# Attention turned by DMA, and a new order in linear attention, in an eight-core transformer layer

**Profile.** The page is one execution under the profiler, slowest core; times in us unless marked ns, Lnnn a source line. Parts: engine busy times, 40 slices in busy tenths (PEclk is TensorE's granted clock), DMA queues, the critical chain, the costliest instruction groups (busy, mean ns, idle before and its releaser), DMA issues.

```text
span 2833.3 us, 67642 instructions; the slowest of 8 cores (2817.8 to 2833.3 us)
## 1 busy us (share of the span) xinstructions
PE 2745.1 (97%) x25186; PEld 1479.6 (52%) x25186; DVE 978.1 (35%) x1824; ACT 1594.1 (56%) x1864; POOL 1021.8 (36%) x1121
## 2 busy tenths in 40 slices
PE   4999999999999999999999998999999999999999
PEld 3666666666666665444444444445445444444444
DVE  6222225522222223232222214666666622222221
ACT  5999999988988897132332323444444432222222
POOL 5544445544434453032252212333334432232221
PEclk9999999999999999999999999999999999999999
DMA  5141123122122238554566216233325472554220
GB/s 155 34 71 30 45 62 88 45 82 65 43 73 73 73 78 199 170 125 101 124 126 130 75 57 149 75 98 108 90 75 119 87 171 75 127 117 114 75 77 36
DMA packets 203386, 263.25 MB, mean 93 GB/s; under 512 B 119040, under 2 KB 139584, under 8 KB 203072
## 3 DMA queue, kind: packets, MB, share of 16 engines
q1 hardware_dynamic: 174544, 197.78, 23.9%
q0 software_dynamic: 28528, 61.14, 13.8%
HBM read 211.92 MB, written 67.11 MB: 98 GB/s over the span
## 4 chain that ended last, share of the span: by engine, by line
PE 93%; ACT 2%; issue 2%; DVE 1%; DMA 0%; POOL 0%; SPq 0%; ACTq 0%; another core or an unknown queue 0%; DVEq 0%; POOLq 0%
PE wide L1177 16%; PE wide L1155 16%; PE bank L1072 11%; PE wide L1052 10%; PE wide L1196 8%; PE bank L1018 7%; PE wide L1211 7%; PE bank L1307 4%; PE bank L1022 4%; PE bank L1029 4%; PE bank L1211 4%; ACT af L1807 1%; ACT e_sb L1725 1%; PE bank L1025 1%; PE wide L1242 1%
## 5 line engine op out<-in xcount | busy, mean ns | idle before, releaser
L1725 ACT ACTIVATE e_sb<-wide 128x1024 bf16<-128x1024 f32 x1024 | 972.0, 1036 | 101.9 <-PE wide L1052 79.7
L1155 PE MATMUL wide<-f_xnT,w1s 128*128 128x512 bf16 x2048 | 447.6, 379 | 0.0
L1177 PE MATMUL wide<-h_sb,w2s 128*128 128x512 bf16 x2048 | 445.8, 379 | 0.0
L1733 ACT ACTIVATE h_sb<-wide,b1f 128x512 bf16<-128x512 f32 x256 | 175.7, 687 | 469.2 <-PE wide L1155 468.2
L1072 PE MATMUL bank<-v_h,e_sb 128*128 128x65 bf16 x8192 | 348.4, 194 | 8.3 <-issue 5.0
L1072 PEld LDWEIGHTS bank<-v_h,e_sb 128*128 128x128 bf16 x8192 | 286.2, 98 | 118.6 <-issue 118.0
L1052 PE MATMUL wide<-q_h,k_h 64*128 64x256 bf16 x4096 | 320.4, 273 | 9.4 <-ACT e_sb L1725 7.2
L1155 PEld LDWEIGHTS wide<-f_xnT,w1s 128*128 128x128 bf16 x2048 | 200.1, 98 | 240.6 <-issue 0.5
L1177 PEld LDWEIGHTS wide<-h_sb,w2s 128*128 128x128 bf16 x2048 | 200.4, 98 | 239.9
L1575 DVE SCALAR_TENSOR_TENSOR f_xt<-wide,f_xt 128x512 f32<-128x512 f32 x128 | 88.6, 692 | 561.8 <-PE wide L1196 484.7
L553 POOL TENSOR_TENSOR rt<-rsw,sin_t 128x512 bf16<-128x512 bf16 x126 | 145.3, 1153 | 344.5 <-DMA rsw<-raw 344.5
(11 more groups left out here) (249 smaller groups left out, 3090.9 us busy)
## 6 DMA issues: line engine op xcount, KB each, us to landing
f_xt<-xs SPq DMA_DIRECT2D x64, 512.0 KB, 4.3
x_res<-xin SPq DMA_DIRECT2D x44, 512.0 KB
rsw<-raw SPq DMA_DIRECT2D x512, 32.0 KB, 1.9
xs<-x_res SPq DMA_DIRECT2D x32, 512.0 KB, 3.4
xs<-f_xt SPq DMA_DIRECT2D x32, 512.0 KB, 4.8
b_xt<-xs SPq DMA_DIRECT2D x32, 512.0 KB
xs<-b_xt SPq DMA_DIRECT2D x32, 512.0 KB, 2.9
yout<-f_xt SPq DMA_DIRECT2D x32, 512.0 KB, 5.1
```

Of the source, the lines that this page charges most:

```text
L1155: ins = t.matmul(half[fc % 2], f.w1[s][:, c, fc * 128:(fc + 1) * 128], f.xnT[G % 2][:, c, :], start=(c == 0), stop=(c == NCH - 1))
L1177: ins = t.matmul(half[2 + jc % 2], f.w2[s][fc // 8][:, fc % 8, jc * 128:(jc + 1) * 128], f.h[:, fc, :], start=(fc == 0), stop=(fc == NFC - 1))
L1725: a.activation(e_sb[i % NE][:], wide[i % 3][:].rearrange("p a b -> p (a b)"), AF.Exp, scale=INV_SCALE_A).then_inc(sm["ex"], N("ex", i))
L1733: a.activation(F_[n].h[:, fc, :], half[fc % 2], AF.Gelu, bias=b1f[:, s, fc:fc + 1]).then_inc(sm["hev"], N("hev", (n, G, fc)))
```

**Old kernel.**

| what | before |
|---|---|
| profiled execution | 2834.83 us |
| span of its slowest core | 2833.3 us (cores 2817.8 to 2833.3) |
| granted TensorE clock | 0.994 to 0.997 |
| TensorE busy | 2745.1 us (97%) |
| ScalarE busy | 1594.1 us (56%) |
| VectorE busy | 978.1 us (35%) |
| GpSimd busy | 1021.8 us (36%) |
| chain that ended last | TensorE 93% |
| exponentials of softmax attention, ScalarE | 972.0 us, 1036 ns each, 1024 of them |
| DMA | 263.25 MB, mean 93 GB/s |

**Reference program.**

```python
x = x + softmax_attention(layernorm(x))   # 16 heads of 64, RoPE, out @ Wo.T
x = x + ffn(layernorm(x))
x = x + linear_attention(layernorm(x))    # over batch-major x, below
x = x + ffn(layernorm(x))

# softmax attention, per head
scores = softmax(einsum('bhqd,bhkd->bhqk', rope(q), rope(k)) / sqrt(D))
out = einsum('bhqk,bhkd->bhqd', scores, v)

# linear attention, buckets of 64 tokens
q = softmax(q * scale, axis=-1)
k = elu(k * scale) + 1.0
k_cumsum = cumsum(bk.sum(axis=-2), axis=-2)
context = cumsum(einsum('bhund,bhune->bhude', bk, bv), axis=2)
context = context / (k_cumsum[..., None] + EPS)
context = pad(context, one bucket in front)[:, :, :-1]
attn = einsum('bhund,bhude->bhune', bq, context)

# ffn: a router on the last token picks one of 8 experts for the sequence
h = gelu(hidden @ W1[sel] + b1[sel]);  r = h @ W2[sel] + b2[sel]
out = hidden + 0.3 * (r @ Wo + bo)
```

**Change tried.** In softmax attention the units "tr", "x" and "f" go: SyncE issues a DMA transpose in their place, and readers wait on its semaphore. The other fillers are laid out anew. Of the second sequence's output units 12 in place of 14 stand in the last iteration, and 20 in place of 18 after it. In linear attention the turned queries come by DMA into a new SBUF buffer `qnT`; the order within a tile becomes key sums, query projection, first half of attention, key projection, second half, value projection, output projection. VectorE and ScalarE follow that order. The first two tiles of linear attention are turned at the end of the feed-forward before it.

```diff
...
+    qnT = put(202.25, "qnT", [128, 2, NCH, 128], BF16)
...
         return (15, *range(15))[u // 2] if s == 0 else u // 2
+
+    O_TAILS = {8: "oooo", 9: "oorr", 10: "oero", 11: "oooo", 12: "oooo", 13: "oooo", 14: "oo-o"}
...
-                put_unit(put_unit(put_unit(w, ("k", j, g_), *k), ("v", j, g_), *v), ("q", j, g_), *q)
-
-        if it > 0:
-            put_unit(1 if it < 15 else 12, ("tr", it - 1, 1), 8)
-        put_unit(17, ("tr", it, 0), 8)
...
-        elif it < 6 or it == 14:
...
-        elif it < 8:
-            layout = ("kvqxkxvqxx", "kxvxqxkvxq") if it == 6 else ("xkvxqxkxvxq", "xkxvqxkvq")
...
-        elif it < 14:
-            project((2, 9, 18), (4, 4), (4, 4), (4, 4))
-            for a, w in zip("kvq", (25, 27, 29) if it < 11 else (25, 28, 30)):
-                put_unit(w, (a, j, 3), *((4, 4) if w > 25 or it < 11 else (3, 3, 2)))
...
+        elif it < 15:
+            for g_, tail in enumerate(O_TAILS.get(it, "----")):
+                if tail == "-":
+                    group(8 * g_, g_, three, two, three)
+                elif tail == "r":
...
+                else:
+                    put_unit(group(8 * g_, g_, two, two, two), ("o", 0, placed[0]), *two)
...
         else:
-            for u, w in ((29, 1), (30, 5), (31, 9)):
-                put_unit(w, ("o", 0, u), 3, 3, 2)
-            for k, w in ((2, 4), (3, 8), (0, 14), (1, 16)):
-                put_unit(w, ("f", k), 8)
-            for u in range(14):
-                put_unit(18 + u, ("o", 1, u), 8)
...
+            for w in range(0, 18, 2):
+                put_unit(w, ("o", 0, placed[0]), *two)
+                placed[0] += 1
+            for u in range(12):
+                put_unit(20 + u, ("o", 1, u), 8)
...
+    X_STATS[6 * 32 + 1] = 7
+    X_STATS.update({6 * 32 + 12 + 2 * (tt - 8): tt for tt in range(8, NT)})
+    X_APPLY = {6 * 32 + 7 + 2 * tt: tt for tt in range(NT)}
+    X_TURN = {6 * 32 + 8 + 2 * tt: tt for tt in range(NT)}
+    F_STATS = {14 * 32 + 8: 2, 14 * 32 + 24: 3, 15 * 32 + 9: 0, 15 * 32 + 10: 1}
+    F_APPLY = {15 * 32 + 1: 2, 15 * 32 + 5: 3, 15 * 32 + 12: 0, 15 * 32 + 15: 1}
+    F_TURN = {w + 1: k for w, k in F_APPLY.items()}
...
+    def turn(sy, dst, src, sem, key):
+        sy.dma_start_transpose(dst, src).then_inc(sm[sem], N(sem, key, 16))
...
+    def sp_turn_x(sy, tt):
+
+        if tt % 4 == 0:
+            sy.wait_ge(sm["fmm"], V("fmm", ("q", 7, tt // 4)))
+        sy.wait_ge(sm["lnv"], V("lnv", (0, 1, tt)))
+        turn(sy, xT[tt // 4][:, :, tt % 4 * 128:(tt % 4 + 1) * 128], a_xn[tt % 2][:], f"xt{tt % 4}", tt)
+        if tt + 8 < NT:
+            load_ln(sy, 1, tt + 8)
+
+    def sp_turn_o(sy, it, part):
+
+        if it == 14:
+            sy.wait_ge(sm["fmm"], V("fmm", ("o", 0, (17, 31)[part])))
+        sy.wait_ge(sm["nrm"], V("nrm", (it, 4 * part + 3)))
+        turn(sy, oT[it // NP][it % NP][:, part * 1024:(part + 1) * 1024].rearrange("p (c t) -> p c t", c=NCH),
+             on[part][:].rearrange("p c d -> p (c d)"), f"ot{part}", it)
+
+    def sp_turn_first(sy, k):
+
+        sy.wait_ge(sm["lnv"], V("lnv", (1, k)))
+        turn(sy, F_[1].xnT[0][:, :, k * 128:(k + 1) * 128], a_xn[0][:], f"ft{k}", (1, k))
...
+            if w % 32 == 1 and 0 < it < 15:
+                sp_turn_o(sy, it - 1, 1)
+            if (it, w % 32) == (15, 18):
+                sp_turn_o(sy, 14, 1)
+            if w % 32 == 17 and it < 15 or (it, w % 32) == (15, 18):
+                sp_turn_o(sy, it, 0)
+            if w in X_TURN:
+                sp_turn_x(sy, X_TURN[w])
...
+            if w in F_TURN:
+                sp_turn_first(sy, F_TURN[w])
...
+    def sp_turn_q(sy, n, j):
+
+        sy.wait_ge(sm["qn"], V("qn", (n, j)))
+        if j > 1:
+            sy.wait_ge(sm["qte"], V("qte", (n, j - 2, 1)))
+        turn(sy, qnT[:, j % 2, :, :], qn_[:, j % 2, :], f"qt{j % 2}", (n, j))
...
-        for j in range(4):
-            sp_turn_b(sy, n, j)
+        for j in range(2):
+            sp_turn_q(sy, n, j)
+            sp_turn_b(sy, n, j + 2)
         for k in range(nk):
...
+            if k + 2 < nk:
+                sp_turn_q(sy, n, k + 2)
             if k + 4 < nk:
                 sp_turn_b(sy, n, k + 4)
...
-        if kind == "tr" and lo == 0:
-            t.wait_ge(sm["nrm"], V("nrm", (unit[1], 4 * unit[2] + 3)))
+            if kind == "k" and lo == 0 and j == NP:
+                for i in range(4):
+                    t.wait_ge(sm[f"xt{i}"], V(f"xt{i}", 4 * g_ + i))
+        if kind == "o" and lo == 0:
+            part = o_tile(unit[1], unit[2]) // 8
+            t.wait_ge(sm[f"ot{part}"], V(f"ot{part}", unit[1] * NP + NP - 1))
         if kind == "o" and lo == 0 and unit[2] == 0:
             for hf in range(2):
                 t.wait_ge(sm[f"wo{hf}"], V(f"wo{hf}", 0))
-        if kind in "xf" and lo == 0:
-            t.wait_ge(sm["lnv"], V("lnv", (0, 1, unit[1]) if kind == "x" else (1, unit[1])))
...
-            elif kind == "tr":
-                ins = t.transpose(flip(b)[:, c, :], on[unit[2]][:, c, :], ident[:])
...
-                xn = a_xn[unit[1] % 2 if kind == "x" else 0]
-                ins = t.transpose(flip(b)[:, c, :], xn[:, c * 128:(c + 1) * 128], ident[:])
...
+        def keysums(p):
+
...
+                ins = t.matmul(ks8[:, c, :], kp[:, p % 2, c * 128:(c + 1) * 128], mask2[:],
+                               start=(c == 0), stop=(c == NCH - 1), skip_group_check=True)
...
+            t.wait_ge(sm["aev"], V("aev", (n, p, 1)))
+            if p % NT == 0:
+                t.wait_ge(sm["az"], V("az", (n, p)))
+            for hf in range(2):
+                if p + 1 < nj:
+                    t.wait_ge(sm["kst"], V("kst", (n, p + 1, "out", hf)))
...
+                    ins = t.matmul(half[6 + hf], af[:, p % 2, c, :], x_o[:, c, hf * 512:(hf + 1) * 512],
...
         for j in range(nj + 1):
-            p = j - 1
+            p, step = j - 1, j - NT - 3
+            if p >= 0:
+                keysums(p)
             if j < nj:
                 t.wait_ge(sm[f"bt{j % 2}"], V(f"bt{j % 2}", (n, j)))
                 if j > 0:
                     t.wait_ge(sm["vcp"], V("vcp", (n, j - 1, 1)))
                 proj(j, x_q, "wq", 0, "bq_")
-            if p >= 0:
-                t.wait_ge(sm["qn"], V("qn", (n, p)))
-                if p > 0:
-                    t.wait_ge(sm["qte"], V("qte", (n, p - 1, 1)))
-                pe_flip(t, qn_[:, p % 2, :], 5, "qt", (n, p))
...
-            if j < nj:
-                if j > 1:
-                    t.wait_ge(sm["res"], V("res", (n, j - 2, 1)))
-                proj(j, x_k, "wk", 6, "bk_")
             else:
                 pe_hidden(t, 3, 0, 0)
                 pe_hidden(t, 3, 0, 1)
             if p >= 0:
                 attend(p, 0)
                 context(p, 0)
-
-            step = j - NT - 3
-            if 0 <= step < 4:
-                t.wait_ge(sm["qte"], V("qte", (n, p, 1)))
-                pe_router(t, 3, 0, step, 5)
             if j < nj:
-                t.wait_ge(sm["qsm"], V("qsm", (n, j, "sub")))
-                proj(j, x_v, "wv", 0, "bv_")
+                if j > 1:
+                    t.wait_ge(sm["res"], V("res", (n, j - 2, 1)))
...
             if p >= 0:
                 attend(p, 1)
                 context(p, 1)
...
+            if j < nj:
+                t.wait_ge(sm["qsm"], V("qsm", (n, j, "sub")))
+                proj(j, x_v, "wv", 0, "bv_")
+            else:
                 pe_hidden(t, 3, 0, 4)
                 pe_hidden(t, 3, 0, 5)
             if p >= 0:
-                if j < nj:
-                    t.wait_ge(sm["kst"], V("kst", (n, j, "out")))
-                t.wait_ge(sm["aev"], V("aev", (n, p, 1)))
...
+                output(p)
...
         v.wait_ge(sm["pv"], V("pv", it * NTL + 8 * G + 7))
+        if G % 4 == 0 and it > 0:
+            v.wait_ge(sm[f"ot{G // 4}"], V(f"ot{G // 4}", it - 1))
...
-        elif kind == "tr":
-            s, hp = unit[1] // NP, unit[1] % NP
-            ins = v.tensor_copy(oT[s][hp][:, unit[2] * 1024:(unit[2] + 1) * 1024],
-                                flip(b).rearrange("p c t -> p (c t)"))
...
-        elif kind == "x":
-            tt = unit[1]
-            ins = v.tensor_copy(xT[tt // 4][:, :, tt % 4 * 128:(tt % 4 + 1) * 128], flip(b))
-        else:
-            k = unit[1]
-            ins = v.tensor_copy(F_[1].xnT[0][:, :, k * 128:(k + 1) * 128], flip(b))
...
+        if key[0] == 0 and key[2] > 1:
+            v.wait_ge(sm[f"xt{(key[2] - 2) % 4}"], V(f"xt{(key[2] - 2) % 4}", key[2] - 2))
+        elif key[0] == 1 and key[1] != 2:
+            turned_in(v, 1, {3: 2, 0: 3, 1: 0}[key[1]])
...
-            v.tensor_tensor(qts[:, p % 2, :, sl], flip(5)[:, :, sl],
+            v.tensor_tensor(qts[:, p % 2, :, sl], qnT[:, p % 2, :, sl],
...
-            if j >= 2:
-                residual(j - 2)
-            if j < nj:
-                v.wait_ge(sm["bq_"], V("bq_", (n, j, 1)))
-                v.reduce_max(mx16[:], qv, axis=AX.X).then_inc(sm["qsm"], N("qsm"))
```

(196 more changed lines are left out.)

31 lines of the change are left out of this document (4 added, 27 removed), and 3 rows, old and new, of the table TAIL.

**Estimate beforehand.** TensorE was taken to bound both stages, with ScalarE nearly level in softmax attention up to 470 us. Linear attention's 30 us, plus 20 and 3 us in softmax attention, gave 53 us: 2782 us, range 2766 to 2806.

**After the run.** The edit hardly moved the run time (+0.29%).

The kernel became slightly slower: 2843.66 us (median of 14 runs) against 2835.14 us, ratio 1.0029 with a 95% interval of 1.002 to 1.0038.

The account below looks back on a forecast made before the run.

Parts of the forecast that it names:

- TensorE bounds both stages, and 52.2 us of transposes leave it: Softmax and linear attention: TensorE sheds transposes of attention results (19.9 us), normalised rows (12.8 us) and linear attention's queries (19.5 us).
- the 23 us counted for it: Softmax attention: 20 us gained after iteration 5, and before that perhaps 3 of 7 us beside ScalarE's 96%.
- 7 us were set aside: Linear attention: 30 of 37 us counted, since queries travel by DMA, 3.1 us to landing, and a few may show.
- The rival, SyncE's queue that holds things back at every tile: SyncE's in-order waits delay stores, loads, swaps; 32 full landings cost 99 us, giving 2882 us; slower by over 0.2%: 0.04.
- The 17.5 us in which the output projection waited for ScalarE: Linear attention: wait for ScalarE's copy of the attention result; most goes, as the second half is copied before value projection.

**Why the prediction was wrong.**

The forecast was 2782 us, 53 us faster; the measured ratio is 1.0029, slower. The main cause is that TensorE now waits for turns by DMA that land late while expert weights are being gathered: on the chain 8.58, 9.84 and 25.00 us in place of the 3.1 us that was read. With the first feed-forward tiles, the last iteration's two attention results and the queries turned by TensorE again, and all else of the change kept, the kernel took 2792.1 us, 0.9836 of before and 51.6 us less than the changed kernel.

- *TensorE bounds both stages, and 52.2 us of transposes leave it.* Right about the work. In softmax attention up to the last iteration the change wins 30.5 us (1049.2 to 1018.7), though some 12 us of that are six output units moved into the last iteration (an estimate, 2.0 us each). With the last iteration's turns on TensorE the stage ends 25.4 us earlier (1124.6 to 1099.2), some 4 us of it by two output units moved past its end. That leaves some 21 us, near the 23 us counted for it.
- *Nothing was set aside for the last iteration of softmax attention, whose turns went to DMA as well.* This is the first step that failed. It went from 75.4 to 107.0 us. One turn of a first feed-forward tile took 25.00 us to land, in a stretch of 80 us with 14 weight gathers beside stores and loads; VectorE stood 17.1 us before its only buffer, the residual sums stood behind it, and TensorE lost its bank for 13.2 us; then it waited 10.4 us for an attention result. With the first tiles turned by TensorE the iteration took 92.2 us, with the two attention results as well 80.5 us. That the gathers stretched this landing is inferred from linear attention, where they were moved away; here they were not.
- *Turns land in 3.1 us, and a few may show; 7 us were set aside.* The second step that failed, and as large: with the queries turned by TensorE again the kernel took 2813.6 us, 30.1 us less than the changed one, with the longer product of the point below in that figure too. The 3.1 us was a median of turns with a tile of slack, from 1800 to 2200 us, which is mostly quiet. The trace of the kernel before already had 9.8 us in the median and 12.2 us at most from 2110 to 2200 us. The query's turn has no such slack. On the chain there, two of the changed kernel's took 8.58 and 9.84 us, and tiles 22 to 31 took 167.4 us in place of 153.8. With the queries turned by TensorE they took 145.1 us, and with the turns by DMA but the gathers held back 140.9 us (the late weights then cost 28.8 us behind them).
- *The rival, SyncE's queue that holds things back at every tile.* Its time, 2882 us, was wrong, and its mechanism was the smaller part: with the same queue order and no gathers beside it, the turns landed in 3.0 us. But the queue did hold things back, the other way round. The two late query turns stood 2.6 and 4.3 us behind a store that SyncE waited for, with the query ready. The danger was a few long landings in a busy stretch, not 32 equal ones.
- *Not in the sum at all: the product of turned queries and key sums.* It was taken as the same work read from another place. It went from 687 to 1071 ns, because both its inputs now lie in SBUF and it stops while GpSimd adds the bias (2.35 us). Without that addition it took 688 ns, and tiles 2 to 22 took 319.8 in place of 332.2 us. These 12.4 us, the gain of leaving the addition out as a whole, are as much as the transposes of 20 tiles cost TensorE (19.5 us for 32 tiles, so about 12 us). The Trainium skill, SBUF — State Buffer, section "Who interferes with whom", has this rule: a VectorE instruction with two SBUF inputs contends with a GpSimd instruction that reads SBUF. By that rule the traces agree: 1071 ns from SBUF beside the addition, 688 ns from SBUF without it, 685 ns from PSUM with it.
- *The 17.5 us in which the output projection waited for ScalarE.* Right. The output projection's wait is 0.0 in the changed kernel. With the queries on TensorE before and after, the new order is worth 8 to 11 us in tiles 2 to 22 (340.6 us before, 329.9 and 332.9 us in two kernels) and 8.7 us in tiles 22 to 31, together 16 to 19 us.
- *The clock, which was left out of the sum.* The granted clock was 0.66 from 1040 to 1060 us, in which TensorE stood for 13.2 us until 1052.9 us. It fell in that stand, and from 1054 to 1057 us TensorE worked without a gap at 0.50, which is the lower of its two levels (1.2 and 2.4 GHz). The mean of the cores fell from about 0.995 to 0.986; with the turns back on TensorE it was 0.993 to 0.997. So it is an effect of the waits; what it cost beside them was not measured by itself.

**What to carry to other kernels.**

A transpose moved from a full TensorE to DMA saves its busy time only while its landing is hidden: read the longest landing in the busiest DMA stretch, not the median (12.2 us against 3.1 us in the kernel before), and move only the turns with that much slack. Here all attention results could go but the two that the last iteration waits for, and the queries could not. What made the queries' turns a loss were their neighbours: with the gathers held back tiles 22 to 31 took 140.9 us, and without GpSimd's addition tiles 2 to 22 took 319.8 us, against 145.1 and 329.9 us with TensorE's turns. When an operand moves from PSUM to SBUF, look at what GpSimd does at that moment. Look also at what the issuing queue waits for just ahead of a transfer that is needed at once. And look at the iteration in which weights for the next stage are fetched as a stage of its own, since there a late landing stops TensorE and lowers its clock too.

**What was not expected of the hardware.**

- Turns of the same size landed in 3.0 us in the quiet and up to 25.00 us beside weight gathers, at a DMA share of about 0.9 to 1.2. The Trainium skill, DMA: Bandwidth & Descriptors, section "Issuing engines are not separate DMA queues", says that DMAs started by the scalar, sync or gpsimd engine run on the same 16 DMA engines and interleave. The traces agree: in tiles 22 to 31 turns issued by SyncE landed in 3.0 us with GpSimd's gathers held back, and two on the chain in 8.58 and 9.84 us beside them.
- VectorE's 128x512 product took up to 3446 ns against 694 ns at most without the addition beside it, while its median stayed at 691 ns: most products were untouched and a few were much longer. In a pair that began 0.40 us after an addition, the addition ended at 1985.88 us and the two products at 1987.03 us, after 3.10 us. That fits products that stand until the addition is done, though no run shows it product by product.
